# One-hot tables of the first expert choice in bf16, their sum as three additions, and the token table as two bf16 tables

## The chip, the cores and the metric

One core of a Trainium2 chip runs the whole program in one launch. The metric is the device time of one execution in microseconds, smaller is better; the time given for a kernel is the median of several executions. Engines are named as in the profile: PE (TensorE, matrix multiplications), PEld (its weight loads), DVE (VectorE), ACT (ScalarE), POOL (GpSimd), SP (the engine that issues most DMAs).

## The reference, cut to what matters

Two decoder layers over x of 16 sequences of 128 tokens of width 256; each layer is self-attention, cross-attention and a mixture of experts, with a layer norm behind each. The change touches the expert choice of the first layer's mixture:

```python
scores = sigmoid(x @ gate_w); scores_b = scores + bias          # 2048 tokens, 64 experts
group_scores = sum(top_k(scores_b by group of 8, 2)); keep 4 of 8 groups
topk_ids = top_k(masked scores_b, 6)                             # six experts per token
# tokens of an expert in order of their number, at most CAP = 48; the rest is dropped
buf = zeros(64, 49, 256).at[expert, slot].set(x[token])
out = (silu(buf @ w_gate) * (buf @ w_up)) @ w_down
y = sum over the six choices of weight * out[expert, slot]
```

So for each (expert, slot) the kernel needs the number of the token that sits there: a table of 64 x 48 numbers between 1 and 2048, or 0 for an empty slot.

## The kernel before, in words

The program is a row of stages: `front`, `experts`, `conv_attention`, `latent_attention`, `mixture`. Only `front` is touched. It runs self-attention (tiles A_), cross-attention (B_) and the choice of experts (C_) of the first layer as one software pipeline. A slot `s` of the pipeline works on four neighbouring sequences at once, each in another phase; within a slot the list `order` says what each engine issues, one after the other, and every engine walks through the same list. Engines wait for one another by counting semaphores (`Tally`), and DVE waits for its own results by `link`.

The choice works on groups of sequences, `GROUP_ROWS`: three of four sequences (0, 1, 2) and two of two (3, 4). One sequence's 128 tokens lie on the 128 partitions. Each group goes through 13 pieces, `choose(k, g)`, that the function `choice_plan` spreads over the "choose" steps of some slots. Pieces that matter here:

- k = 4: the six best experts of each token and their indices (`eidx`, `eidx_f`);
- k = 5: `onehot[token, row, choice, expert]`, an equality of a row 0..63 with the index, repeated 64 times;
- k = 6: `chosen`, the sum of the six one-hot rows, then running sums over rows (`earlier`). PE then counts with two matmuls (step "count") how many tokens of each expert come before;
- k = 7, 8, 10, 11: one-hot times score or slot, and sums over the experts; k = 11 ends with `spot[token, row, choice, place]`, the one-hot of the place 0..47;
- step "weigh" on ACT: `spot` times the token's number;
- step "table" on PE: for each row and choice, `onehot` (as weights, 64 wide) times weighed `spot` (48 columns), summed in `p_c[0:64, 0:48]`;
- k = 12: the group's table is added to `table`.

PE may not write p_c for the next sequence ("vB") before k = 12 has read it. Behind the last slot the table is turned on PE, cast to `token_at`, and the `experts` stage gathers by it. After sequence 15 has left the attention phases, groups 3 and 4 remain, and with them nothing else to do.

Of the kernel before, what the change touches and what calls it, by code (L numbers as in the profile page):

```python
# [15 lines left out]
P = 128  # L16
# [240 lines left out]
def front(nc, sems, const, x_in, wq, wk, wv, wo, ctx_in, wqT, wkT, wvT, bq, bk, bv, cross_mask,  # L257
# [22 lines left out]
    with ExitStack() as ctx:  # L280
# [75 lines left out]
        eidx = sb("C_eidx", [P, RB, 8], U32)  # L356
        eidx_f = sb("C_eidx_f", [P, RB, 8])
        onehot = sb("C_onehot", [P, RB, TOPK, E_MOE])
        picked = sb("C_picked", [P, RB, TOPK, E_MOE])
# [8 lines left out]
        place6 = sb("C_place6", [P, RB, TOPK])  # L368
        spot = sb("C_spot", [P, RB, TOPK, CAP])
# [93 lines left out]
        def _(dve):  # L463
# [3 lines left out]
            link(dve.memset(earlier[:, RB, :], 0.0))  # L467

# [14 lines left out]
            def choose(k, g):  # L483
# [45 lines left out]
                if k == 4:  # L529
                    apart(dve, const)  # L530
                    for n in range(R4):
                        ins = dve.max(etop[:, n, :], masked[:, n, :])
                    link(ins)
                    apart(dve, const)
                    for n in range(R4):
                        ins = dve.max_index(eidx[:, n, :], etop[:, n, :], masked[:, n, :])
                    link(ins)
                    link(dve.tensor_copy(eidx_f[:, 0:R4, :], eidx[:, 0:R4, :]))
                if k == 5:
                    tabled.wait(dve, g - 1)  # L540
                    link(dve.tensor_tensor(onehot[:, 0:R4, :, :],
                                           const["iota"][:, 0:E_MOE].unsqueeze(1).unsqueeze(1).to_broadcast(RE),
                                           eidx_f[:, 0:R4, 0:TOPK].unsqueeze(3).to_broadcast(RE), ALU.is_equal))
                if k == 6:
                    counted.wait(dve, g - 1)
                    with nc.allow_low_precision(reason="small counts are exact"):
                        dve.tensor_reduce(chosen[:, 0:R4, :], onehot[:, 0:R4, :, :].rearrange("p r k e -> p r e k"), AX.X,
                                          ALU.add).then_inc(chosen_ready.sem, 1)
# [26 lines left out]
                if k == 11:  # L575
# [4 lines left out]
                    tabled.wait(dve, g - 1)  # L580
                    dve.tensor_tensor(spot[:, 0:R4, :, :],
                                      const["iota"][:, 0:CAP].unsqueeze(1).unsqueeze(1).to_broadcast(RP),
# [8 lines left out]
                if k == 12:  # L591
                    tabled.wait(dve, g)
                    if g == 0:
                        ins = dve.tensor_copy(table[:, :], p_c[0:E_MOE, 0:CAP])
                    else:
                        ins = dve.tensor_tensor(table[:, :], table[:, :], p_c[0:E_MOE, 0:CAP], ALU.add)
                    ins.then_inc(table_read.sem, 1)
                    table_read.wait(dve, g)
# [86 lines left out]
            dve.tensor_scalar(table[:, :], table[:, :], 1.0, 0.0, ALU.subtract, ALU.max).then_inc(table_read.sem, 1)  # L685
# [38 lines left out]
        def _(act):  # L724
            act.wait_ge(s_ones, 2)

            def step(name, k, b):
# [70 lines left out]
                if name == "weigh":  # L798
                    for g in weigh_at[b]:
                        spots_ready.wait(act, g)  # L800
                        first, rows = GROUP_ROWS[g]
                        for n in range(rows):
                            ins = act.activation(spot[:, n, :, :], spot[:, n, :, :], ACT.Copy,
                                                 scale=const["token"][:, first + n:first + n + 1])
                        ins.then_inc(weighed.sem, 1)
# [15 lines left out]
        def _(pe):  # L821
# [6 lines left out]
            def step(name, k, b):  # L828
# [121 lines left out]
                if name == "table":  # L950
                    for g in table_at[b]:
# [4 lines left out]
                        for n, j in pairs:  # L956
                            ins = pe.matmul(p_c[0:E_MOE, 0:CAP], onehot[:, n, j, :], spot[:, n, j, :],
                                            start=((n, j) == pairs[0]), stop=((n, j) == pairs[-1]))
# [1564 lines left out]
```

## Time and profile before

| | us |
|---|---|
| median of 3 runs | 1922.43 (1920.88 to 1927.54) |
| the profiled execution | 1919.25, of it span 1917.5 |
| `front`, from the start to the last cast of `token_at` | 0 to 439.6 |
| its pipelined part, and the part behind sequence 15 | 40 to 402, and 402 to 441.6 |
| busy in the span: PE / PEld / DVE / ACT / POOL | 1647.3 / 1319.3 / 1080.8 / 833.2 / 581.6 |

A row of the timeline is: start in us from the span's start, duration in us, engine, line, operation, tile written<-tiles read, shapes, count; in brackets the engine's idle time before it and the instruction that ended it. A row that merges several instructions shows their total. A row of groups has count, busy us and mean ns of one instruction.

### The profile page before, as it was taken

Reading aid. Unit: us, or ns where it says so; the run is one execution under the profiler, and the core shown is the slowest. Engines: PE = TensorE matmul, PEld = TensorE weight load, DVE = VectorE, ACT = ScalarE, POOL = GpSimd, SP = SyncE. Lnnn points to the kernel's source line nnn. Section 1 sums busy time; section 2 is a strip of 40 time slices with the busy share of each in tenths; the row PEclk is TensorE's granted clock in tenths of the full one; section 3 lists DMA queues with packets and bytes.
Section 4 is the critical chain, followed back from the end, with each engine's and each line's share of the span. In section 5 each row is a group of like instructions: output and inputs, shape, how many; then the busy total and the mean of one; then the engine's idle time right before and its main releaser. Section 6 shows DMA issues by size and latency. Waiting matters only on the chain. (4 is left out here: it accounts for less than half of the span.)

```text
span 1917.5 us, 34955 instructions
## 1 busy us (share of the span) xinstructions
PE 1647.3 (86%) x10260; PEld 1319.3 (69%) x10260; DVE 1080.8 (56%) x2920; ACT 833.2 (43%) x2581; POOL 581.6 (30%) x676
## 2 busy tenths in 40 slices
PE   3988888735846999999999998799999979999998
PEld 1776666523425888788788887466666658888887
DVE  3357667673435654554465453266666646666665
ACT  2676657312312544444444443355565642222222
POOL 0010001005443554455355432133333322222221
PEclk9799889756977999999999999799999989999999
DMA  3011111006835112112211110111111100000000
GB/s 112 22 54 52 43 42 53 14 4 170 238 89 121 23 27 35 30 23 34 30 28 23 20 51 6 41 41 41 57 39 39 54 20 15 19 16 16 25 16 11
DMA packets 77700, 85.99 MB, mean 45 GB/s; under 512 B 17153, under 2 KB 64545, under 8 KB 77569
## 3 DMA queue, kind: packets, MB, share of 16 engines
q1 hardware_dynamic: 59680, 60.03, 10.8%
q0 software_dynamic: 7680, 19.41, 6.6%
q10 hardware_dynamic: 10208, 4.95, 1.1%
q8 instruction: 65, 1.06, 0.2%
q14 instruction: 67, 0.54, 0.1%
HBM read 72.82 MB, written 11.53 MB: 44 GB/s over the span
## 5 line engine op out<-in xcount | busy, mean ns | idle before, releaser
L1513 POOL TENSOR_TENSOR F_rot<-F_r_cos,F_r_sin 128x512 f32<-128x512 f32 x96 | 123.3, 1289 | 79.5 <-DVE F_r_sin L1609 79.5
L2267 ACT ACTIVATE H_hT_high<-H_h_masked 128x512 fp32r<-128x512 f32 (+1 forms) x80 | 45.5, 568 | 204.7 <-DVE H_h_masked L2345 200.2
L1370 PE MATMUL F_p_proj<-F_high,F_x_high 128*128 128x512 f32 x256 | 115.6, 452 | 20.1 <-ACT F_x_high L1457 11.6
L2281 POOL TENSOR_TENSOR H_gated<-H_gate,H_weight 128x512 f32<-128x512 f32 x64 | 67.4, 1054 | 193.2 <-ACT H_gate L2262 186.6
L1427 PE MATMUL F_p_y<-F_wo,F_oT 128*128 128x256 f32 x512 | 122.1, 382 | 0.2 <-ACT F_oT L1486 0.2
L1480 ACT ACTIVATE F_probs<-F_p_s,F_nmax 128x128 f32<-128x128 f32 x256 | 90.6, 368 | 38.9 <-DVE F_nmax L1614 38.7
L1501 POOL DMA_INDIRECT G_wo<-slot_y,F_rows_at x96 | 93.4, 973 | 43.4 <-issue 26.5
L1427 PEld LDWEIGHTS F_p_y<-F_wo,F_oT 128*128 128x128 f32 x512 | 94.2, 192 | 11.6 <-ACT F_oT L1486 0.5
L1370 PE MATMUL F_p_proj<-F_high,F_x_low 128*128 128x512 f32 x256 | 102.2, 399 | 0.0
L1370 PE MATMUL F_p_proj<-F_low,F_x_high 128*128 128x512 f32 x256 | 102.0, 398 | 0.0
L1961 ACT ACTIVATE G_probs<-G_p_s,G_nmax 128x128 f32<-128x128 f32 x256 | 90.4, 381 | 26.4 <-DVE G_nmax L2043 26.4
L1985 POOL TENSOR_TENSOR G_pn<-G_probs,G_rinv 128x512 f32<-128x512 f32 x64 | 66.5, 1040 | 111.6 <-DVE G_rinv L2048 111.6
L1623 DVE COPY F_pT<-F_p_t 128x512 f32<-128x512 f32 x64 | 44.0, 687 | 87.4 <-PE F_p_t L1410 87.4
L1606 DVE TENSOR_TENSOR F_r_cos<-F_p_proj,F_rope 128x512 f32<-128x512 f32 x96 | 65.5, 682 | 40.2 <-PE F_p_proj L1370 40.2
L2339 DVE TENSOR_TENSOR H_h<-H_p_u,H_gated 128x512 f32<-128x512 f32 x64 | 44.3, 692 | 73.2 <-POOL H_gated L2281 71.5
L1518 POOL TENSOR_TENSOR F_pn<-F_probs,F_rinv 128x512 f32<-128x512 f32 x64 | 69.5, 1087 | 49.6 <-DVE F_rinv L1619 49.5
L2232 PE MATMUL H_p_y<-H_high,H_hT_high 128*128 128x256 f32 x272 | 80.6, 296 | 0.0
L756 ACT ACTIVATE A_probs<-A_p_score,A_nmax 128x128 f32<-128x128 f32 x256 | 73.9, 396 | 15.0 <-DVE A_nmax L618 15.0
L881 PEld LDWEIGHTS A_p_o<-A_v_tok,A_pT 128*128 128x128 f32 x512 | 69.8, 208 | 10.2 <-ACT A_pT L762 9.0
L2232 PE MATMUL H_p_y<-H_low,H_hT_high 128*128 128x256 f32 x272 | 75.7, 278 | 0.0
L2232 PE MATMUL H_p_y<-H_high,H_hT_low 128*128 128x256 f32 x272 | 75.6, 278 | 0.0
L1370 PEld LDWEIGHTS F_p_proj<-F_high,F_x_high 128*128 128x128 f32 x256 | 49.4, 193 | 36.9 <-ACT F_x_high L1457 12.2
(355 smaller groups left out, 4739.0 us busy)
## 6 DMA issues: line engine op xcount, KB each, us to landing
D_w_gu<-L_w_gate_up SPq DMA_DIRECT2D x32, 384.0 KB, 5.2
G_wo<-L_w_experts SPq DMA_DIRECT2D x16, 408.0 KB, 3.5
D_w_d<-L_w_down SPq DMA_DIRECT2D x32, 192.0 KB, 6.5
D_raw_weights<-L_w_pack SPq DMA_DIRECT2D x16, 256.0 KB, 6.1
slot_y<-D_ys POOLq DMA_DIRECT2D x32, 96.0 KB, 5.2
A_xs<-x SPq DMA_DIRECT2D x16, 128.0 KB, 2.3
B_zs<-ctx SPq DMA_DIRECT2D x16, 128.0 KB, 2.2
rows<-B_z SPq DMA_DIRECT2D x16, 128.0 KB, 1.8
```

What stands on the lines that cost most here:

```text
L756: ins = act.activation(probs[:, k, g, :], bank(k)[:, g * P:(g + 1) * P], ACT.Exp, bias=nmax[:, k, g:g + 1])
L881: ins = pe.matmul(p_o[:, h * HC:(h + 1) * HC], pT[:, k % 2, g * P:(g + 1) * P], v_tok[:, two, h, :], start=True, stop=True)
L1370: ins = pe.matmul(p_proj[k % 2][:, :], x[:, t, :], w[:, t, k * U:(k + 1) * U], start=(n == 0), stop=(n == len(halves) - 1))
L1427: ins = pe.matmul(p_y[:, 0:D], oT[:, k % 2, j * P:(j + 1) * P], wo[:, h, :], start=(h == 0), stop=(h == NH - 1))
L1480: ins = act.activation(probs[:, k % 2, s], p_s[k % 2][:, s], ACT.Exp, bias=nmax[:, k % 2, j:j + 1], accum_out=sums[:, k % 2, j:j + 1])
L1501: pool.indirect_dma_start(out=rows[:, par % 2, j, :], out_offset=None, in_=slot_y, in_offset=bass.IndirectOffsetOnAxis(rows_at[:, par % 2, ...
L1513: pool.tensor_tensor(rot[:, k % 2, :], r_cos[:, k % 2, :], r_sin[:, k % 2, :], ALU.add)\
L1518: pool.tensor_tensor(pn[:, k % 2, :].rearrange("p (j t) -> p j t", j=4), probs[:, k % 2, :].rearrange("p (j t) -> p j t", j=4), rinv[:, k ...
L1961: ins = act.activation(probs[:, k % 2, s], p_s[k % 2][:, s], ACT.Exp, bias=nmax[:, k % 2, j:j + 1], accum_out=sums[:, k % 2, j:j + 1])
L1985: pool.tensor_tensor(pn[:, k % 2, :].rearrange("p (j t) -> p j t", j=4), probs[:, k % 2, :].rearrange("p (j t) -> p j t", j=4), rinv[:, k ...
L2232: ins = pe.matmul(p_y[:, 0:D], h_half[:, k % 2, j * P:(j + 1) * P], w[:, e, :], start=(e == 0 and w is wd_high and h_half is hT_high), sto ...
L2281: pool.tensor_tensor(gated[:, k % 2, :].rearrange("p (e f) -> p e f", e=4), gate[:, k % 2, :].rearrange("p (e f) -> p e f", e=4), weight[: ...
```

## The change

The comparison row 0..63, the indices, the one-hot matrices and `place6` get bf16 copies or become bf16. The sum over the six choices, one reduction that read with a stride, becomes an addition of choices 0..2 to 3..5 and two additions of the halves. The product `picked` stays f32 and moves into memory that is free by then. ACT no longer scales `spot` in place by the token's number in f32: it writes `token`, two bf16 tables side by side, one scaled by (number within the sequence + 1) and one by (sequence + 1). PE multiplies both with one bf16 matmul of 96 columns for each row and choice. Their two sums go to `halves`, and at the end one more instruction makes 128 x the second + the first. Two waits change with it: DVE's `spot` waits for the ACT step of the group before, and ACT waits for the table of the group before. No instruction changes its place in the order of an engine; each edit replaces or adds instructions where the old ones stood.

```diff
+        iota_b = sb("C_iota_b", [P, E_MOE], BF16)
+        eidx_b = sb("C_eidx_b", [P, RB, 8], BF16)
         eidx_f = sb("C_eidx_f", [P, RB, 8])
-        onehot = sb("C_onehot", [P, RB, TOPK, E_MOE])
-        picked = sb("C_picked", [P, RB, TOPK, E_MOE])
+        onehot = sb("C_onehot", [P, RB, TOPK, E_MOE], BF16)
+        pairs3 = sb("C_pairs3", [P, RB, TOPK // 2, E_MOE], BF16)
+        picked = w_raw[:, 0, :].rearrange("p (r k e) -> p r k e", r=RB, k=TOPK)
...
-        place6 = sb("C_place6", [P, RB, TOPK])
-        spot = sb("C_spot", [P, RB, TOPK, CAP])
+        place6 = sb("C_place6", [P, RB, TOPK], BF16)
+        spot = sb("C_spot", [P, RB, TOPK, CAP], BF16)
+        token = sb("C_token", [P, RB, TOPK, 2, CAP], BF16)
+        halves = sb("C_halves", [E_MOE, 2, CAP])
...
+            link(dve.tensor_copy(iota_b[:, :], const["iota"][:, 0:E_MOE]))
...
-                    link(dve.tensor_copy(eidx_f[:, 0:R4, :], eidx[:, 0:R4, :]))
+                    dve.tensor_copy(eidx_f[:, 0:R4, :], eidx[:, 0:R4, :])
+                    link(dve.tensor_copy(eidx_b[:, 0:R4, :], eidx[:, 0:R4, :]))
                 if k == 5:
                     tabled.wait(dve, g - 1)
                     link(dve.tensor_tensor(onehot[:, 0:R4, :, :],
-                                           const["iota"][:, 0:E_MOE].unsqueeze(1).unsqueeze(1).to_broadcast(RE),
-                                           eidx_f[:, 0:R4, 0:TOPK].unsqueeze(3).to_broadcast(RE), ALU.is_equal))
+                                           iota_b[:, :].unsqueeze(1).unsqueeze(1).to_broadcast(RE),
+                                           eidx_b[:, 0:R4, 0:TOPK].unsqueeze(3).to_broadcast(RE), ALU.is_equal))
                 if k == 6:
                     counted.wait(dve, g - 1)
                     with nc.allow_low_precision(reason="small counts are exact"):
-                        dve.tensor_reduce(chosen[:, 0:R4, :], onehot[:, 0:R4, :, :].rearrange("p r k e -> p r e k"), AX.X,
-                                          ALU.add).then_inc(chosen_ready.sem, 1)
+                        link(dve.tensor_tensor(pairs3[:, 0:R4, :, :], onehot[:, 0:R4, 0:TOPK // 2, :],
+                                               onehot[:, 0:R4, TOPK // 2:TOPK, :], ALU.add))
+                        link(dve.tensor_tensor(chosen[:, 0:R4, :], pairs3[:, 0:R4, 0, :], pairs3[:, 0:R4, 1, :], ALU.add))
+                        dve.tensor_tensor(chosen[:, 0:R4, :], chosen[:, 0:R4, :], pairs3[:, 0:R4, 2, :], ALU.add)\
+                           .then_inc(chosen_ready.sem, 1)
...
-                    tabled.wait(dve, g - 1)
+                    weighed.wait(dve, g - 1)
                     dve.tensor_tensor(spot[:, 0:R4, :, :],
-                                      const["iota"][:, 0:CAP].unsqueeze(1).unsqueeze(1).to_broadcast(RP),
+                                      iota_b[:, 0:CAP].unsqueeze(1).unsqueeze(1).to_broadcast(RP),
...
+                    sums = p_c[0:E_MOE, 0:2 * CAP].rearrange("p (a c) -> p a c", a=2)
                     if g == 0:
-                        ins = dve.tensor_copy(table[:, :], p_c[0:E_MOE, 0:CAP])
+                        ins = dve.tensor_copy(halves[:, :, :], sums)
                     else:
-                        ins = dve.tensor_tensor(table[:, :], table[:, :], p_c[0:E_MOE, 0:CAP], ALU.add)
+                        ins = dve.tensor_tensor(halves[:, :, :], halves[:, :, :], sums, ALU.add)
...
-            dve.tensor_scalar(table[:, :], table[:, :], 1.0, 0.0, ALU.subtract, ALU.max).then_inc(table_read.sem, 1)
+            link(dve.scalar_tensor_tensor(out=table[:, :], in0=halves[:, 1, :], scalar=float(P), in1=halves[:, 0, :],
+                                          op0=ALU.mult, op1=ALU.add))
+            dve.tensor_scalar(table[:, :], table[:, :], 1.0 + P, 0.0, ALU.subtract, ALU.max).then_inc(table_read.sem, 1)
...
                         spots_ready.wait(act, g)
+                        tabled.wait(act, g - 1)
                         first, rows = GROUP_ROWS[g]
+                        act.activation(token[:, 0:rows, :, 0, :].rearrange("p n k c -> p (n k) c"),
+                                       spot[:, 0:rows, :, :].rearrange("p n k c -> p (n k) c"), ACT.Copy,
+                                       scale=const["token"][:, 0:1])
                         for n in range(rows):
-                            ins = act.activation(spot[:, n, :, :], spot[:, n, :, :], ACT.Copy,
-                                                 scale=const["token"][:, first + n:first + n + 1])
+                            ins = act.activation(token[:, n, :, 1, :], spot[:, n, :, :], ACT.Copy,
+                                                 scale=float(first + n + 1))
                         ins.then_inc(weighed.sem, 1)
...
-                            ins = pe.matmul(p_c[0:E_MOE, 0:CAP], onehot[:, n, j, :], spot[:, n, j, :],
+                            ins = pe.matmul(p_c[0:E_MOE, 0:2 * CAP], onehot[:, n, j, :],
+                                            token[:, n, j, :, :].rearrange("p a c -> p (a c)"),
                                             start=((n, j) == pairs[0]), stop=((n, j) == pairs[-1]))
```

## Rows read from the trace of the kernel before

**Rows 1.** Windows: us, busy (instructions) by PE, PEld, DVE, ACT, POOL; PEclk, DMA, GB/s

```profile
40.00:402.00 362.00, 292.17 (x2159) 229.77 (x2154) 228.45 (x712) 220.76 (x629) 30.49 (x94) 0.86 0.12 37
402.00:441.60 39.60, 11.71 (x105) 10.48 (x104) 25.60 (x88) 2.14 (x5) 0.00 (x0) 0.54 0.00 1
```

**Rows 2.** Timeline around piece 6 of group 0

```profile
186.42 1.17 PE L864 MATMUL A_p_score<-A_kT,A_qT 16*128 16x128 f32 x32
187.03 2.81 DVE L547 TENSOR_REDUCE C_chosen<-C_onehot 128x256 bf16<-128x1536 f32 x1
...
189.76 0.16 DVE L549 COPY C_earlier<-C_earlier 128x64 bf16<-128x64 bf16 x1
...
190.75 1.28 DVE L618 TENSOR_REDUCE A_nmax<-A_p_score 128x4 f32<-128x512 f32 x2
191.47 1.14 ACT L756 ACTIVATE A_probs<-A_p_score,A_nmax 128x128 f32<-128x128 f32 x4 [2.65 <-DVE A_nmax L618]
```

**Rows 3.** Timeline behind piece 6 of group 2

```profile
363.09 1.03 PE L919 MATMUL B_p_b<-B_k,B_q 128*128 128x256 f32 x4
...
365.33 0.68 DVE L656 TENSOR_REDUCE B_nmax<-B_p_b 128x2 f32<-128x512 f32 x1
```

**Rows 4.** Groups of DVE instructions by shape, 0 to 441 us

```profile
L541 DVE TENSOR_TENSOR C_onehot<-const_iota,C_eidx_f 128x1536 f32<-128x1536 f32 x3 | 5.3, 1758 | 0.1
...
L552 DVE TENSOR_TENSOR C_earlier<-C_earlier,C_chosen 128x64 bf16<-128x64 bf16 x16 | 3.1, 192 | 0.5
...
L572 DVE TENSOR_TENSOR C_slot<-C_slot,C_full 128x256 f32<-128x256 f32 x3 | 1.3, 425 | 0.1
...
L518 DVE TENSOR_TENSOR C_geq<-const_iota,C_gidx_f 128x64 f32<-128x64 f32 x2 | 0.4, 224 | 0.1
```

**Rows 5.** Timeline: weigh, table and piece 12 of group 0

```profile
232.64 1.79 ACT L803 ACTIVATE C_spot<-C_spot,const_token 128x288 f32<-128x288 f32 x4
...
234.34 0.57 ACT L762 ACTIVATE A_pT<-A_p_t 128x512 f32<-128x512 f32 x1
...
234.97 1.10 PE L881 MATMUL A_p_o<-A_v_tok,A_pT 128*128 128x17 f32 x8 [1.52 <-ACT A_pT L762]
...
248.23 2.97 PE L957 MATMUL C_p_c<-C_spot,C_onehot 128*64 128x48 f32 x48 [0.36 <-issue]
251.31 0.20 DVE L594 COPY C_table<-C_p_c 64x48 f32<-64x48 f32 x1 [4.65 <-PE C_p_c L957]
```

**Rows 6.** Timeline from sequence 15's end to the finished table

```profile
393.79 2.08 PE L934 MATMUL B_p_b<-B_aT,B_vT 128*128 128x256 f32 x4 [1.07 <-ACT B_aT L796]
...
402.48 4.81 PE L957 MATMUL C_p_c<-C_spot,C_onehot 128*64 128x48 f32 x48 [0.36 <-issue]
...
407.32 0.96 DVE L541 TENSOR_TENSOR C_onehot<-const_iota,C_eidx_f 128x768 f32<-128x768 f32 x1 [7.53 <-PE C_p_c L957]
408.32 1.45 DVE L547 TENSOR_REDUCE C_chosen<-C_onehot 128x128 bf16<-128x768 f32 x1
...
434.30 0.96 ACT L803 ACTIVATE C_spot<-C_spot,const_token 128x288 f32<-128x288 f32 x2 [16.14 <-DVE C_spot L581]
...
435.31 2.79 PE L957 MATMUL C_p_c<-C_spot,C_onehot 128*64 128x48 f32 x24 [7.33 <-ACT C_spot L803]
438.21 0.20 DVE L596 TENSOR_TENSOR C_table<-C_table,C_p_c 64x48 f32<-64x48 f32 x1 [3.38 <-PE C_p_c L957]
```

**Rows 7.** Groups of ACT instructions by shape, 0 to 441 us

```profile
L741 ACT ACTIVATE A_q_tok<-A_p_score,A_xscale 128x512 f32<-128x512 f32 x16 | 10.9, 684 | 2.5 <-PE A_p_score L845 2.3
...
L744 ACT ACTIVATE A_v_tok<-A_p_score,A_xscale 128x256 f32<-128x256 f32 x16 | 7.5, 468 | 0.0
...
L803 ACT ACTIVATE C_spot<-C_spot,const_token 128x288 f32<-128x288 f32 x16 | 7.3, 521 | 31.0 <-DVE C_spot L581 31.0
...
L778 ACT ACTIVATE B_vT<-C_p_c 128x256 f32<-128x256 f32 x16 | 6.1, 384 | 23.8 <-PE C_p_c L911 23.8
```

**Rows 8.** Windows: the 5 us behind the wait of rows 2

```profile
190.00:195.00 5.00, 2.22 (x6) 1.53 (x7) 3.90 (x13) 2.94 (x10) 0.19 (x1) 0.65 0.01 3
```

## The prediction

> **What bounds the kernel now.** The whole page says PE is 86% busy, but the change lies in `front` alone, so I read stretches of that stage. The windows show two regimes [rows 1]. From 40 to 402 us PE is busy 292 of 362 us, with DVE and ACT near 60%: no engine is full, so what counts is which engine holds up the others at the places where the choice's pieces stand. From 402 to 441.6 us, behind the last sequence, the busy times of PE, DVE and ACT add up to 39.4 of 39.6 us: one instruction at a time, and each microsecond saved there is a microsecond of the kernel. So I went through the timeline at each touched piece and asked of each: who waits behind it? The experts' stage needs the finished table for its first gather, so what `front` saves moves everything behind it forward.
>
> **Piece 6, the sum over choices.** For four rows the reduction takes 2.73 us from its start to the next instruction's [rows 2], 1.8 ns per element, where an f32 two-input operation takes 1.04: (1758 - 425) ns over 1280 elements, and 0.16 us fixed [rows 4]. The additions have 768, 256 and 256 elements, all bf16. For their rate there is one row: 64 bf16 elements take 192 ns, 64 f32 elements 224 [rows 4]. The 32 ns less are half of 64 x 1.04, so bf16 runs at about 0.52 ns per element. That gives 0.56 + 0.29 + 0.29, with 0.06 for two links and 0.08 of overlap of the last one with its follower: 1.1 us, 1.6 less. At the f32 rate it would be 1.8, 0.95 less; these are the bounds. For two rows: 1.36 (1.45 less that overlap) becomes 0.8, 0.6 less [rows 6].
>
> Who waits: in group 0 the score matmuls end at 187.6, but DVE gets to their maximum only at 190.75, and ACT stands idle 2.65 us for it [rows 2]. So the 1.6 us are all on the path. Group 1 repeats this at 278 us. In group 2 the follower is the cross-attention maximum: its input is ready at 364.1, it starts at 365.3 [rows 3], so 1.1 of 1.6 us count, then PE is late next. Groups 3 and 4 lie in the serial part, 0.6 each. **Together -5.5** (at the f32 rate -3.2).
>
> **The table on PE.** Each f32 matmul is two instructions, 48 in a four-row group: 2.97 us, 60 ns each, in the pipelined part; 4.81 us, 98 ns, in group 2; 24 in 2.79 us in groups 3 and 4 [rows 5, 6]. The new one is one instruction with the same 64 weights and 96 columns. What sets the 60 ns? The mix matmuls have 128 weights and only 17 columns and take about 0.13 us each (8 in 1.10 us) [rows 5], twice the 60 ns for twice the weights. So the pace follows the width of the weights, and I keep it per instruction: half as many instructions. Group 0: 24 x 0.06 + 0.1 = 1.54, 1.4 less, and likewise group 1. Group 2: 24 x 0.098 + 0.2 = 2.5, 2.3 less. Group 4: 12 x 0.11 + 0.2 = 1.5, 1.3 less. Group 3's table runs beside DVE's pieces 0 to 4 of group 4: nothing. The bounds are 96 columns at 2.4 GHz, 40 ns (80 at 1.2 GHz), and no gain, one new instruction as dear as the two old. All four are on the path: in groups 0 and 1 DVE stands 4.65 us for the table and PE may not go on before DVE has read it [rows 5]; in group 2 DVE stands 7.53 us, in group 4 3.38 us [rows 6]. **Together -6.4** (0 to -8).
>
> A rule speaks for the middle and against the floor. The Trainium skill, "TensorE: Matmul & The Clock Gate", section "Weight-path perf modes", has fast weight loads only for 128 weights that are not fp32; ours are 64. By that rule the load keeps its pace as I assume; with fast loads the floor of 40 ns would come near and the sum would be about 1.5 us better.
>
> **The ACT step.** Now four activations of 288 elements take 1.79 us, two 0.96, so they overlap by about 0.09 [rows 5, 6]. An activation with a scale read from memory takes 684 ns for 512 elements and 468 for 256: 0.84 ns per element. Without such a scale 256 take 384 [rows 7]. The new step has one activation over the whole group, 1152 elements: 0.52 + 864 x 0.84 = 1.25 us, and four of 288 with a fixed scale, 0.41 each. With overlaps: 1.16 + 3 x 0.32 + 0.41 = 2.5 us, 0.7 more. Two rows: 0.67 + 0.32 + 0.41 = 1.4, 0.45 more. In groups 0 and 1 the copy of `pT` stands behind it, and PE already waits 1.52 us for that [rows 5]; in group 2 the copy of `aT` does, PE waits 1.07 [rows 6]. So 0.7 counts each time. In group 3 only the hidden table is later; in group 4 all 0.45 count. **Together +2.6.** bf16 output could be dearer; nothing in the rows says so (upper bound: every activation half as long again, +6).
>
> **Comparisons (pieces 5 and 11).** They become bf16, but one input repeats a single element along the innermost dimension. The nearest row in shape is the comparison itself, 1.04 ns per element [rows 4]; the row at the double rate has no repeated input. I take no gain. The bound is the double rate, a rival below. The Trainium skill, "Vector Engine (DVE) Microarchitecture Reference", section "5.1 Performance modes", says that one element read again and again as an input of a two-source op with 2-byte operands ran at the single rate; no run here shows it yet. The products of pieces 7 and 10 still read one f32 input and write f32: no change.
>
> **Small things.** The second cast of the indices is about 0.1 us, hidden everywhere except in group 4, where DVE is never idle before it. Piece 12 reads 96 columns in place of 48: +0.05, four times on the path. The additional instruction at the end, linked: 0.2 like the addition at 438.21 [rows 6]. The copy of the 0..63 row runs at the start while the weights load. The new waits are met long before: group g - 1 was weighed and tabled one slot or more ago. **Together +0.5.**
>
> **Sum:** -5.5 - 6.4 + 2.6 + 0.5 = -8.8 us. The profiled execution took 1919.25 (span 1917.5 and 1.75 around it), 3.2 below the median shown; so 1910.4 in its terms, and 1922.4 - 8.8 = 1913.6 for the median. Runs of this kernel differ by some 0.3% (5.8 us); that is what a measurement can tell from no change.
>
> **Rivals.**
> 1. The comparisons double their rate. Pieces 5 and 11 of groups 3 and 4 save 0.4 + 0.3 us each, group 2's piece 11 0.6, those of groups 0 and 1 0.3 each as far as they hold up DVE: 2.6 more, 1911.0. For it: all operands are 16 bit, as in the fast row. Against: the repeated input. 0.12.
> 2. PE gains nothing by bf16: a new instruction costs what the two old ones did. Then -2.4, 1920.0, no change to be told. For it: twice the columns. Against: the pace of the mix matmuls. 0.10.
> 3. The additions run at the f32 rate: -6.5, 1915.9, just faster. 0.07; one row of 64 elements is thin evidence for the double rate.
> 4. The clock gives more back. Behind the wait at 191 us PE was busy 2.22 of 5 us at a granted clock of 0.65 [rows 8]. With 1.6 us less of waiting in groups 0 and 1 the clock may stay up; two such stretches of 5 us at full clock would be worth up to 2 x 1.7 us. 1910.5. 0.10.
> 5. The other side: the clock takes it all. PE's wait behind the ACT step grows from 1.52 to 2.2 us in groups 0 and 1, near the size of the one at 191. Each further 5 us at 1.2 in place of 2.4 GHz costs up to 2.5 us. To eat 8.8 us takes four of them, and to be slower by 0.3% six, but only three such waits grow in the pipelined part. Six would give 1928.5 or so. 0.04.
> The forecast itself: 0.54; the rest (0.03) for no change by causes not seen.
>
> **Numbers.** Faster by over 0.3%: the forecast, rivals 1, 3 and 4, 0.83. Within: rival 2 and the rest, 0.13. Slower: 0.04. The range reaches from rival 1 with 2 us of rival 4, 1909, to rival 2, 1919.5.
>
> **What would show it.** Right: three DVE additions near 0.56, 0.29 and 0.29 us, and ACT's wait before its exponentials in group 0 near 1.0 in place of 2.65; 24 table matmuls in about 1.5 and 2.5 us; an ACT step of 2.5 us; comparisons still at 1.76 us; the last cast of `token_at` at about 431 in place of 439.6 us. Wrong: comparisons under 1 us (rival 1), table matmuls over 2.5 us at full clock (rival 2), or more windows of granted clock near 0.5 between 230 and 330 us (rival 5).

## The result, and the profile after

| | before | after |
|---|---|---|
| median (us) | 1919.48 of 15 runs (1910.93 to 1927.85) | 1908.10 of 15 runs (1898.90 to 1914.54) |
| profiled execution (us), span | 1919.25, 1917.5 | 1904.42, 1902.6 |
| last cast of `token_at` ends | 439.6 | 426.9 |
| busy: PE / PEld / DVE / ACT / POOL | 1647.3 / 1319.3 / 1080.8 / 833.2 / 581.6 | 1636.2 / 1309.0 / 1075.4 / 834.8 / 581.0 |

The ratio is 0.9942 [0.9922, 0.9962]: 11.1 us faster, between 7.3 and 15.0. The forecast was 1913.6, or 8.8 less. The time lies just below the range (1909 to 1919.5). Of the 5.5 us between forecast and time, 3.0 are the kernel before, whose median was 1922.43 over three runs and 1919.48 over fifteen. Taken off the first of the two medians, the measured gain would have given 1911.3, inside the range.

The pipelined part of [rows 1] in the profile of the changed kernel (windows), up to the last norm of sequence 15:

```profile
40.00:390.89 350.89, 287.85 (x2092) 225.41 (x2092) 221.68 (x717) 221.43 (x628) 30.50 (x94) 0.85 0.13 38
```

[rows 1] cut the trace before at 402 us, 2.6 us behind the start of that norm. To compare like with like, here is the part from the start of that norm (399.38 and 390.89 us) to the end of the last cast, before and then after (windows):

```profile
399.38:439.64 40.26, 13.39 (x110) 11.70 (x110) 25.64 (x87) 2.52 (x6) 0.00 (x0) 0.54 0.01 4
```
```profile
390.89:426.92 36.03, 7.43 (x62) 5.63 (x62) 24.80 (x93) 3.48 (x8) 0.00 (x0) 0.50 0.01 4
```

The serial stretch is 4.2 us shorter; PE gave up 6.0 us there, DVE 0.8, and ACT took 1.0 more.

Timeline around piece 6 of group 0 in the changed kernel, the answer to [rows 2]:

```profile
184.15 0.54 DVE L554 TENSOR_TENSOR C_pairs<-C_onehot 128x768 bf16<-128x768 bf16 x1
...
184.72 0.29 DVE L556 TENSOR_TENSOR C_chosen<-C_pairs 128x256 bf16<-128x256 bf16 x1
185.04 0.29 DVE L557 TENSOR_TENSOR C_chosen<-C_chosen,C_pairs 128x256 bf16<-128x256 bf16 x1
185.25 0.17 DVE L559 COPY C_earlier<-C_earlier 128x64 bf16<-128x64 bf16 x1
...
186.97 1.14 ACT L769 ACTIVATE A_probs<-A_p_score,A_nmax 128x128 f32<-128x128 f32 x4 [1.04 <-DVE A_nmax L629]
```

The piece takes 1.10 us (184.15 to 185.25) in place of 2.73, and ACT's wait falls from 2.65 to 1.04 us: all 1.6 us arrive at this wait. In group 2 the follower now waits for PE (timeline; in [rows 3] the same four matmuls took 1.03 us):

```profile
354.82 1.91 PE L936 MATMUL B_p_b<-B_k,B_q 128*128 128x256 f32 x4
...
356.77 0.69 DVE L667 TENSOR_REDUCE B_nmax<-B_p_b 128x2 f32<-128x512 f32 x1 [1.81 <-PE B_p_b L936]
```

That PE would be late next was forecast, but not by how much. The granted clock is 0.50 here (351 to 354 us), and from the start of piece 6 (352.76) to this row it takes 4.01 us, where it was 3.71 before: none of the 1.1 us arrives. In the two further executions of the changed kernel (e6, e10) it is 3.55 us, again with matmuls of 1.91, and 2.44 us with matmuls of 1.03; in the second execution of the kernel before (e5) 3.69. Of the ten executions that have the bf16 additions, three show matmuls of 1.03 us and 2.44 to 2.45 us, the other seven slower matmuls and 3.22 to 4.01 us. So group 2's share comes where PE has the full clock.

ACT step, table and piece 12 of group 0 (timeline of the changed kernel, the answer to [rows 5]):

```profile
229.02 1.24 ACT L816 ACTIVATE C_token<-C_spot,const_token 128x1152 bf16<-128x1152 bf16 x1
230.17 1.42 ACT L820 ACTIVATE C_token<-C_spot 128x288 bf16<-128x288 bf16 x4
...
232.12 1.18 PE L898 MATMUL A_p_o<-A_v_tok,A_pT 128*128 128x17 f32 x8 [2.30 <-ACT A_pT L775]
...
245.33 1.18 PE L974 MATMUL C_p_c<-C_token,C_onehot 128*64 128x96 bf16 x24 [0.36 <-issue]
246.62 0.25 DVE L605 COPY C_halves<-C_p_c 64x96 f32<-64x96 f32 x1 [2.86 <-PE C_p_c L974]
```

The ACT step is 2.57 us long (229.02 to 231.59), and PE waits 2.30 us behind it, 0.78 more than before. The 24 matmuls take 1.18 us, not the 1.54 I had: from their start to DVE's copy 1.29 us, before 3.08.

The part behind sequence 15, the answer to [rows 6] (timeline):

```profile
386.00 2.08 PE L951 MATMUL B_p_b<-B_aT,B_vT 128*128 128x256 f32 x4 [1.84 <-ACT B_aT L809]
...
388.69 0.48 DVE L681 SCALAR_TENSOR_TENSOR B_y<-B_p_b,B_bias,A_z 128x256 f32<-128x256 f32 x1
...
393.99 2.10 PE L974 MATMUL C_p_c<-C_token,C_onehot 128*64 128x96 bf16 x24 [0.36 <-issue]
396.13 0.96 DVE L548 TENSOR_TENSOR C_onehot<-C_iota_b,C_eidx_b 128x768 bf16<-128x768 bf16 x1 [4.83 <-PE C_p_c L974]
397.12 0.36 DVE L554 TENSOR_TENSOR C_pairs<-C_onehot 128x384 bf16<-128x384 bf16 x1
...
423.94 1.17 PE L974 MATMUL C_p_c<-C_token,C_onehot 128*64 128x96 bf16 x12 [7.80 <-ACT C_token L820]
425.21 0.25 DVE L607 TENSOR_TENSOR C_halves<-C_halves,C_p_c 64x96 f32<-64x96 f32 x1 [2.24 <-PE C_p_c L974]
425.49 0.20 DVE L696 SCALAR_TENSOR_TENSOR C_table<-C_halves 64x48 f32<-64x48 f32 x1
```

From a table's first matmul to DVE's next instruction: 2.14 us in place of 4.84 in group 2, and 1.27 in place of 2.90 in group 4. The first two rows hold something the prediction missed. PE waits 1.84 us for `aT`, 0.77 more than before. But its result is ready at 388.1, and DVE, with nothing idle before it, takes it at 388.69, since it is busy with the choice for group 3. In the trace before, too, the four matmuls ended at 395.87 and that row of DVE began at 397.17 (timeline of the kernel before):

```profile
396.96 0.18 DVE L538 CAST C_eidx_f<-C_eidx 128x16 f32<-128x16 uint32 x1
397.17 0.48 DVE L670 SCALAR_TENSOR_TENSOR B_y<-B_p_b,B_bias,A_z 128x256 f32<-128x256 f32 x1
```

There were 1.3 us in hand. The longer ACT step cost nothing here.

Groups of DVE instructions by shape in the changed kernel, the answer to [rows 4]:

```profile
L548 DVE TENSOR_TENSOR C_onehot<-C_iota_b,C_eidx_b 128x1536 bf16<-128x1536 bf16 x3 | 5.3, 1758 | 0.1
...
L591 DVE TENSOR_TENSOR C_spot<-C_iota_b,C_place 128x1152 bf16<-128x1152 bf16 x3 | 4.1, 1357 | 0.1
...
L554 DVE TENSOR_TENSOR C_pairs<-C_onehot 128x768 bf16<-128x768 bf16 x3 | 1.6, 545 | 0.0
```

The bf16 comparison takes the same 1758 ns as the f32 one, the bf16 addition 0.5 ns per element.

### The profile page after: what moved, and what is told of

Read it like the earlier page. It is cut to its first block and busy times, and to the rows that moved or that the text cites. A ratio compares the mean times of both kernels' runs of the same rounds, so it can differ in the third digit from the quotient of the medians.

```text
span 1902.6 us, 34789 instructions
## 1 busy us (share of the span) xinstructions
PE 1636.2 (86%) x10164; PEld 1309.0 (69%) x10164; DVE 1075.4 (57%) x2937; ACT 834.8 (44%) x2586; POOL 581.0 (31%) x676
## 5 line engine op out<-in xcount | busy, mean ns | idle before, releaser
L898 PE MATMUL A_p_o<-A_v_tok,A_pT 128*128 128x17 f32 x512 | 70.4, 271 | 7.6 <-ACT A_pT L775 7.1
```

The costliest lines, as they stand in the source:

```text
L898: ins = pe.matmul(p_o[:, h * HC:(h + 1) * HC], pT[:, k % 2, g * P:(g + 1) * P], v_tok[:, two, h, :], start=True, stop=True)
```

## The experiments

**Which part brings what.** The first undoes the additions alone, in the changed kernel:

```diff
-    link(dve.tensor_tensor(pairs3[:, 0:R4, :, :], onehot[:, 0:R4, 0:TOPK // 2, :],
-                           onehot[:, 0:R4, TOPK // 2:TOPK, :], ALU.add))
-    link(dve.tensor_tensor(chosen[:, 0:R4, :], pairs3[:, 0:R4, 0, :], pairs3[:, 0:R4, 1, :], ALU.add))
-    dve.tensor_tensor(chosen[:, 0:R4, :], chosen[:, 0:R4, :], pairs3[:, 0:R4, 2, :], ALU.add)\
-       .then_inc(chosen_ready.sem, 1)
+    dve.tensor_reduce(chosen[:, 0:R4, :], onehot[:, 0:R4, :, :].rearrange("p r k e -> p r e k"), AX.X,
+                      ALU.add).then_inc(chosen_ready.sem, 1)
```

> The changed kernel with one edit undone: the sum over six choices is again one reduction, now reading the bf16 one-hot. Theory A (the stride between neighbours is what made the reduction dear, 1.8 ns per element): it stays at 2.8 us for four rows and 1.45 for two, ACT waits about 2.65 us again in group 0, and the kernel is some 5 us slower than the changed one (about 0.997 of before). Rival B (the price came from 4-byte elements): about 1.75 us, so that most of the gain of piece 6 stays without the additions, and the kernel is within 2 us of the changed one.

Measured: 1919.52 us, ratio 0.999 [0.9964, 1.0015]. Its DVE groups by shape:

```profile
L554 DVE TENSOR_REDUCE C_chosen<-C_onehot 128x256 bf16<-128x1536 bf16 x3 | 8.4, 2797 | 0.0
```

The reduction over bf16 costs what it did over f32 (2802 ns): its price is not the width of the data. The change's own ratio is lower by 0.0048, some 9 us, where the rows give 5.5; the two intervals leave room for both.

The second gives the kernel before the additions alone, in f32:

```diff
-    dve.tensor_reduce(chosen[:, 0:R4, :], onehot[:, 0:R4, :, :].rearrange("p r k e -> p r e k"), AX.X,
-                      ALU.add).then_inc(chosen_ready.sem, 1)
+    pairs3 = w_raw[:, 0, 0:RB * 3 * E_MOE].rearrange("p (r k e) -> p r k e", r=RB, k=3)
+    link(dve.tensor_tensor(pairs3[:, 0:R4, :, :], onehot[:, 0:R4, 0:TOPK // 2, :],
+                           onehot[:, 0:R4, TOPK // 2:TOPK, :], ALU.add))
+    link(dve.tensor_tensor(chosen[:, 0:R4, :], pairs3[:, 0:R4, 0, :], pairs3[:, 0:R4, 1, :], ALU.add))
+    dve.tensor_tensor(chosen[:, 0:R4, :], chosen[:, 0:R4, :], pairs3[:, 0:R4, 2, :], ALU.add)\
+       .then_inc(chosen_ready.sem, 1)
```

> The kernel before with one edit: the sum over six choices is three additions, all else f32. Theory A (the additions gain twice, by the stride and by the 16-bit rate): 0.96, 0.42 and 0.42 us where the bf16 ones take 0.55, 0.29 and 0.29; 0.95 us less than the reduction in groups 0 and 1, of it all on the path; the kernel 3 us faster than before (0.9985). Rival B (f32 additions run as fast as bf16 ones): 0.56 us and 5 us faster.

Measured: 1915.34 us, ratio 0.9974 [0.9951, 0.9997]. DVE groups by shape, and ACT's wait in group 0:

```profile
L548 DVE TENSOR_TENSOR A_w_raw<-C_onehot 128x768 f32<-128x768 f32 x3 | 2.8, 946 | 0.0
...
L550 DVE TENSOR_TENSOR C_chosen<-A_w_raw 128x256 bf16<-128x256 f32 x3 | 1.3, 426 | 0.1
L551 DVE TENSOR_TENSOR C_chosen<-C_chosen,A_w_raw 128x256 bf16<-128x256 bf16 x3 | 1.3, 425 | 0.1
```
```profile
184.14 1.14 ACT L760 ACTIVATE A_probs<-A_p_score,A_nmax 128x128 f32<-128x128 f32 x4 [1.70 <-DVE A_nmax L622]
```

946 + 426 + 425 ns is the f32 bound of the prediction to the step, and the wait falls by the 0.95 us that it gave. The ratio stands for 5 us, where 3 were expected; its interval holds both. One f32 input is enough to keep an addition at the f32 rate: the third one reads one bf16 and one f32 tensor and still takes 425 ns, where two bf16 inputs take 290. Between 545 + 290 + 290 and these lies what bf16 brings in piece 6, 0.67 us in a four-row group.

**What sets the pace of the table's matmuls.** One kernel multiplies the first table alone (48 columns), so its output is not the reference's: the sequence of each token is lost. DVE copies and adds only this table there. The other writes both tables twice into `p_c` (192 columns), of which the second copy is not read.

```diff
-    pe.matmul(p_c[0:E_MOE, 0:2 * CAP], onehot[:, n, j, :], token[:, n, j, :, :].rearrange("p a c -> p (a c)"), ...
+    pe.matmul(p_c[0:E_MOE, 0:CAP], onehot[:, n, j, :], token[:, n, j, 0, :], ...          # 48 columns
+    pe.matmul(p_c[0:E_MOE, 0:4 * CAP], onehot[:, n, j, :],                                # 192 columns
+              token[:, n, j, :, :].rearrange("p a c -> p (a c)").unsqueeze(1).to_broadcast([P, 2, 2 * CAP]), ...
```

> The changed kernel, but PE multiplies only the first of the two token tables: 48 columns in place of 96 (the second table is left out, so all token numbers fall into sequence 0). Rival P (the pace is the width of the weights, as the prediction had it): 24 matmuls still take 1.18 us at full clock. Theory C (the pace is the columns): 24 x 0.02 + 0.2 = 0.7 us. Something between would be a floor by weights of that size.

> The changed kernel, but each table matmul moves its two tables twice, 192 columns, and the second copy is never read. Theory C (columns): 24 x 0.08 + 0.2 = 2.1 us at full clock and 24 x 0.16 + 0.2 = 4.0 at half. Rival P (weights, with room for more columns): well under 2.1.

Measured, one execution each: 1905.54 and 1912.12 us. The table's matmuls of groups 0 and 2 in the timeline with 48 columns, and with 192:

```profile
245.41 0.91 PE L975 MATMUL C_p_c<-C_token,C_onehot 128*64 128x48 bf16 x24 [0.36 <-issue]
393.64 1.45 PE L975 MATMUL C_p_c<-C_token,C_onehot 128*64 128x48 bf16 x24 [0.36 <-issue]
```
```profile
242.81 2.14 PE L974 MATMUL C_p_c<-C_token,C_onehot 128*64 128x192 bf16 x24 [0.36 <-issue]
395.61 4.02 PE L974 MATMUL C_p_c<-C_token,C_onehot 128*64 128x192 bf16 x24 [0.36 <-issue]
```

From 96 to 192 columns 24 matmuls take 0.96 us more in group 0 and 1.92 in group 2: 40 and 80 ns for 96 columns, exactly 2.4 and 1.2 columns per ns, and about 0.2 us once. So at 96 columns the columns alone set the pace. At 48 they would make 20 and 40 ns; with the 0.2 us taken off, the rows give 30 and 52. There another limit shows: the load of the 64 weights, or a price of each instruction whatever it does. These runs do not tell the two apart; they say that the load takes 30 and 52 ns at most. With f32 weights of the same number and 48 f32 columns an instruction took 58 ns at full clock (2.97 us less 0.2, over 48) and 108 at half (2.79 less 0.2, over the 24 of group 4; the 4.81 us of group 2 ran at a granted clock of 0.58). So the pace does not follow the number of weights alone, which is what the prediction had assumed. Whether the f32 weights or the f32 columns cost the rest is not shown, since both changed their type together.

**How much two equal programs differ.** Both kernels once more:

> The kernel before, unchanged, for a second trace. Theory G (the clock's falls differ from one execution to the next, with the same instructions): in the attention slots of 200 to 240 and 290 to 330 us the slot lengths and granted clocks differ by 1 us and more from those of the first trace, while pieces without clock falls agree within 0.05 us. Rival: every slot as before within 0.1 us, so that the 1.3 us that the changed kernel loses in the slot behind group 0's piece 6 come from the change.

> The changed kernel for a second trace. Theory G: slot lengths vary by 1 us and more where the clock falls; 24 table matmuls again 1.18 us at full clock, ACT's step 2.6 us. Rival: all slots as in the first trace.

> The changed kernel once more, on the chip of its neighbours in this list, to tell by what its time stands to the kernel before's on one chip. By the durations that the traces show (additions -5.5, table -8.1, ACT step +2.8, small things +0.5, together -10.3 us) the ratio should be 0.9946; by the forecast's sum of -8.8 us 0.9954; by the two medians of the first result 0.994. If something beyond the touched instructions gave time back, the ratio is under 0.993.

Measured: the kernel before 1921.74, the changed one 1911.86, one execution each; then the changed one 1907.12 us over 12 runs with ratio 0.9952 [0.9927, 0.9978], which cannot tell the sum by durations (0.9946) from the forecast's (0.9954). One program, two executions: windows of the changed kernel's first profile, and of its third (e10).

```profile
40.00:85.00 45.00, 40.33 (x258) 32.23 (x259) 17.16 (x47) 27.76 (x78) 2.60 (x10) 0.70 0.00 1
```
```profile
40.00:85.00 45.00, 37.44 (x290) 30.63 (x295) 17.91 (x48) 31.96 (x91) 3.08 (x10) 0.89 0.08 23
```

Between 40 and 85 us the clock was granted at 0.70 in one and 0.89 in the other, and the same instruction of the pipeline (the layer norm's statistics of the second sequence) started at 83.72 in the one and 77.48 in the other: 6 us apart before any touched piece of a group. So I compare two stretches that leave this out. From sequence 15's layer norm statistics (375.54 us before, 366.98 after) to the start of the last casts (439.25, 426.53), where the clock is low throughout, the two profiles of before take 63.71 and 64.03 us, the three of after 59.55, 59.58 and 59.59: 4.3 less, with hardly any spread. From the seventh slot to the last (layer norm statistics at 177.3 and 375.5 us in the trace before), with the touched pieces of groups 0 and 1 and piece 6 of group 2, before takes 198.2 and 204.4 and after 192.5, 193.9 and 197.5 us: 6.6 less on average, with a spread of 5 to 6 us between executions of one kernel.

Slot by slot (from the self-attention's layer norm statistics of one sequence to the next), the four slots that hold group 0's touched pieces show how such a difference comes about, in us (in the last column, what the measured terms give):

| slot holds | before, e5 | after, e6, e10 | terms |
|---|---|---|---|
| piece 6 | 22.46, 22.44 | 20.40, 20.42, 20.33 | -1.6 |
| nothing touched on the path | 21.93, 21.96 | 23.24, 23.26, 24.65 | 0 |
| the ACT step | 20.77, 20.76 | 21.49, 21.50, 22.51 | +0.8 |
| the table | 25.09, 25.09 | 22.44, 22.47, 23.37 | -1.8 |
| together | 90.25, 90.25 | 87.57, 87.65, 90.86 | -2.6 |

The second row is not in the prediction: 1.3 to 2.7 us are lost again right behind the piece that gained. Windows in that slot, the 5 us from 5.2 us behind its start on, before and after:

```profile
205.00:210.00 5.00, 3.59 (x24) 2.76 (x24) 2.32 (x6) 1.27 (x5) 0.00 (x0) 1.00 0.14 52
```
```profile
200.00:205.00 5.00, 3.59 (x15) 2.72 (x14) 1.18 (x3) 0.87 (x3) 0.00 (x0) 0.72 0.19 68
```

The granted clock is lower there, 0.72 in place of 1.00, in e6 too; in e10 it is 0.78 and then 0.50. The two executions of before agree within 0.03 us in these four slots, so here the first expectation above (differences of 1 us and more between 200 and 240 us) failed; they differ by 3 us in each of the two slots from 268 to 311 us. Whether the shorter piece 6 brings the clock down is not shown: the first experiment (e1), which keeps the reduction, has 25.59 us in the same slot.

**Can the ACT step leave PE's path?** One kernel issues it one slot later in two parts, the first table and row 0 behind "turn_x", the rest behind "turn_out", so that neither stands right ahead of the copy of `pT`. A second one also moves group 2's piece 11 and group 3's pieces 3 and 4.

```diff
-    (None, "choose", 2), (None, "weigh", 0)]
+    ..., (0, "turn_x", 0), (None, "weigh", 0), ..., (2, "turn_out", 0), (None, "weigh", 1), ...
-    for g in weigh_at[b]:
+    for g in weigh_at.get(b - 1, []):
...
-    ((3, 4, 5), (6,), (7, 8)), ((), (9, 10, 11), ()), ((), (12,), ())
+    ((3, 4, 5), (6,), (7, 8)), ((), (9, 10), (11,)), ((), (12,), ())      # second kernel only
-put(NB + 1, 3, ((), (), (0, 1, 2, 3, 4)))
-put(NB + 2, 3, ((5, 6), (9, 7, 8), (10, 11)))
+put(NB + 1, 3, ((), (), (0, 1, 2)))                                       # second kernel only
+put(NB + 2, 3, ((3, 4, 5, 6), (9, 7, 8), (10, 11)))                       # second kernel only
```

> The changed kernel with ACT's step moved from the end of a slot into the next one: the first table and row 0 behind the copy of xqT, where ACT idles 1.67 us, the other rows behind the copy of oqT, where it idles 0.92. Theory W (the step's whole length stands on the path in groups 0, 1 and 2): PE's wait before the mix matmuls falls from 2.30 us to some 0.2, 2.3 less in each of groups 0 and 1 and 1.2 less in group 2, with 0.3 lost each time in the new place: 5 us faster than the changed kernel, 0.9916 of before. Rival V (what waits there next, DVE or the clock, takes it back): within 1.5 us of the changed kernel.

> As the one before, and group 2's piece 11 behind the last softmax of the cross attention in place of ahead of it, and group 3's pieces 3 and 4 one slot later, where DVE idles 4.8 us for the table. Theory W: the last cross-attention maximum starts 2.8 us earlier, its norm some 2.5 earlier, so 2 to 3 us faster than the one before, 0.990 of before. Rival: DVE is the bound there whatever the order, no difference.

Measured: 1906.63 us, ratio 0.996 [0.9935, 0.9985], and 1904.26 us, ratio 0.9939 [0.9915, 0.9962]; neither told apart from the change's own (0.9942, and 0.9952 [0.9927, 0.9978] on this chip). The 5 us expected of the first did not come. PE's wait of 2.30 us is gone in both. Windows of the first of them around group 0, then of the changed kernel:

```profile
225.00:235.00 10.00, 9.07 (x82) 7.37 (x85) 8.23 (x22) 6.94 (x23) 0.39 (x2) 1.00 0.13 49
235.00:245.00 10.00, 7.79 (x41) 7.06 (x41) 6.29 (x14) 8.85 (x22) 1.56 (x4) 0.68 0.33 98
```
```profile
225.00:235.00 10.00, 7.45 (x68) 5.67 (x67) 5.71 (x20) 7.70 (x22) 0.38 (x2) 0.90 0.01 2
235.00:245.00 10.00, 8.50 (x58) 6.66 (x56) 6.64 (x14) 7.53 (x20) 1.55 (x4) 0.93 0.31 84
```

Without the wait PE is busy 9.07 of 10 us at the full clock, and in the next 10 us the clock is granted at 0.68 (0.58 in the second kernel). From the seventh to the last slot they take 197.2 and 194.2 us, no less than after. The slot of group 0's ACT step is shorter in both, 18.73 us in place of 21.49 to 22.51, and the next one longer, 26.40 and 28.05 in place of 22.44 to 23.37. In group 1 it is 18.73 in both in place of 21.40 to 22.52, and the next 26.07 and 21.10 in place of 20.44 to 21.31. So what the move gains is lost again in the next slot in three of four cases. That it is the clock which takes it fits, but one execution of the unchanged order (e10) also shows 0.66 between 225 and 235 us, so this is argued, not shown. The part that the second kernel moved out of the serial end is seen: DVE's wait for group 2's table falls from 4.83 to 2.55 us and the end takes 58.5 us, 1.1 less.

**Does the repeated element hold the comparison back?** One kernel gives `spot` the layout row, place, choice:

```diff
-    spot = sb("C_spot", [P, RB, TOPK, CAP], BF16)
+    iota_k = sb("C_iota_k", [P, CAP, TOPK], BF16)     # each place repeated six times
+    spot = sb("C_spot", [P, RB, CAP, TOPK], BF16)
-    iota_b[:, 0:CAP].unsqueeze(1).unsqueeze(1).to_broadcast(RP), place6[:, 0:R4, :].unsqueeze(3).to_broadcast(RP)
+    iota_k[:, :, :].unsqueeze(1).to_broadcast(RP), place6[:, 0:R4, :].unsqueeze(2).to_broadcast(RP)
```

> The changed kernel, but C_spot is laid out row, place, choice, and a copy of the row 0..47 that repeats each number six times stands in memory, so that no operand of this one bf16 comparison repeats an element along the innermost dimension. ACT reads C_spot with a stride and writes C_token as before. Theory S (the repeated element is what keeps the bf16 comparisons at the single rate): the comparison of a four-row group falls from 1357 ns to about 0.76 us (0.16 + 1152 x 0.52 ns), of a two-row group from 757 to about 0.46 us; that saves 0.3 us each in groups 3 and 4, 0.6 in group 2, and in groups 0 and 1 what of it holds up DVE; 1 to 2 us, a ratio of 0.9935 to 0.994 to the kernel before where the change had 0.994. Rival (an equality, or a 16-bit output of a comparison, has the single rate whatever its operands): 1357 and 757 ns again, the same time. ACT's activations keep 1239 and 426 ns; if the stride costs ACT, they grow and the time with them.

Measured: 1910.56 us, ratio 0.9968 [0.9942, 0.9994]. Groups by shape, DVE and then ACT:

```profile
L593 DVE TENSOR_TENSOR C_spot<-C_iota_k,C_place 128x1152 bf16<-128x1152 bf16 x3 | 2.3, 758 | 0.1
```
```profile
L821 ACT ACTIVATE C_token<-C_spot 128x288 bf16<-128x288 bf16 x16 | 8.0, 567 | 0.0
L818 ACT ACTIVATE C_token<-C_spot,const_token 128x1152 bf16<-128x1152 bf16 x3 | 5.5, 1821 | 0.0
L818 ACT ACTIVATE C_token<-C_spot,const_token 128x576 bf16<-128x576 bf16 x2 | 2.1, 1055 | 26.0 <-DVE C_spot L593 26.0
```

The same ACT groups in the changed kernel:

```profile
L820 ACT ACTIVATE C_token<-C_spot 128x288 bf16<-128x288 bf16 x16 | 5.8, 426 | 0.0
L816 ACT ACTIVATE C_token<-C_spot,const_token 128x1152 bf16<-128x1152 bf16 x3 | 3.7, 1239 | 0.0
L816 ACT ACTIVATE C_token<-C_spot,const_token 128x576 bf16<-128x576 bf16 x2 | 1.5, 774 | 27.1 <-DVE C_spot L591 27.1
```

758 ns in place of 1357: the double rate, and the comparison itself does not stand against it. The Trainium skill, "Vector Engine (DVE) Microarchitecture Reference", section "5.1 Performance modes", says that a 2-byte two-source op that reads one element again and again runs at the single rate; e9 beside the changed kernel agrees. But ACT now reads with a step of 12 bytes, and 288 elements cost 141 ns more, 1152 cost 582. From 576 to 1152 elements it takes 766 ns more, 1.33 ns per element, where it took 465, 0.81. ACT's step grows from 2.57 to 3.7 us, and PE's wait behind it in group 0 from 2.30 to 3.44. By the rows DVE's 0.6 us are more than given back; the ratio's interval overlaps that of the change (0.9952 [0.9927, 0.9978]) and does not decide it.

The last kernel moves the stride on to PE: `token` too is laid out row, table, place, choice, so that ACT reads and writes without a stride and the 96 columns lie 12 bytes apart.

```diff
-    token = sb("C_token", [P, RB, TOPK, 2, CAP], BF16)
+    token = sb("C_token", [P, RB, 2, CAP, TOPK], BF16)
-    token[:, n, j, :, :].rearrange("p a c -> p (a c)")
+    token[:, n, :, :, j].rearrange("p a c -> p (a c)")
```

> The kernel of e9 with the stride moved once more: C_token too is laid out row, table, place, choice, so that ACT reads and writes one element after the other again, and PE reads the 96 columns of a matmul with a step of six elements (12 bytes). Expected: the comparison stays at 758 and 458 ns, ACT's activations return from 1821 and 567 ns to 1239 and 426. Theory F (PE takes strided columns at the pace of contiguous ones): 24 matmuls in 1.18 us in group 0 and 2.10 us in group 2 as in the changed kernel; then 1.0 to 1.7 us of the comparison's gain stay, a ratio of 0.994 to 0.9945. Rival G (strided columns slow PE, as the stride slowed ACT by 0.51 ns per element): up to twice, 2.4 and 4.2 us, and the gain is gone, 0.9955 to 0.997.

Measured: 1917.24 us, ratio 1.0005 [0.998, 1.003]. The table's matmuls of groups 0 and 2 (timeline):

```profile
241.60 3.27 PE L975 MATMUL C_p_c<-C_token,C_onehot 128*64 128x96 bf16 x24 [0.70 <-issue]
402.06 3.27 PE L975 MATMUL C_p_c<-C_token,C_onehot 128*64 128x96 bf16 x24 [0.36 <-issue]
```

3.27 us in both, at a granted clock of 0.87 and 0.50, while contiguous columns took 1.18 and 2.10: less the 0.2 us, 1.33 ns per column, whatever the clock. Neither of the two theories had that: one expected no change, the other at most a doubling. ACT's activations are back at 426 and 1239 ns. The Trainium skill, "Advanced Engine Details and Errata", section "SBUF Cachelines", says that accesses which leave their 16-byte line each time are slower; with 12 bytes between elements three of four do, and e12 and e9 agree. By the rows this costs 2.1 us in groups 0 and 1 each, 1.2 in group 2 and 0.6 in group 4, 6.0 less at most 1.7 of the comparison: 4 to 5 us over the change. It measured 10 (1.0005 against 0.9952), with some 7 us to either side. In the part behind sequence 15's statistics the rows hold: 60.16 us in place of 59.59, where they give 0.5 more. The excess lies in the pipelined part, 207.8 us from the seventh to the last slot in its one profile in place of 192.5 to 197.5; the rest is open, and the profile shows the clock at 0.50 behind group 0's table (245 to 250 us) and from 340 to 350.

**Both later edits together**, the second kernel of the moved ACT step and the fast comparison:

> The two later edits together: the ACT step one slot later in two halves, group 2's and group 3's last pieces moved out of the part behind sequence 15, and the comparison of C_spot without a repeated element. If their gains in the part behind sequence 15 (the table's wait of DVE 4.83 to 2.55 us) and the comparison's 0.3 to 0.6 us add up, it runs 2 to 4 us below the changed kernel of this list, a ratio of 0.992 to 0.993 to the kernel before. Rival: what the moves gain there is lost in the pipelined part to PE's clock, as the windows of the earlier run with these moves suggest; then it equals the changed kernel, 0.994 to 0.995.

Measured: 1905.13 us, ratio 0.9899 [0.9865, 0.9933], beside the change's 0.9952 [0.9927, 0.9978] on the same chip. The medians are only 2.0 us apart, the profiled execution (1907.72) lies above the median, and the intervals touch: it is probably the fastest of these kernels, not certainly. Its end takes 57.7 us, 1.9 less than after; that part is plain. From the seventh to the last slot its one profile shows 200.6 us, no less than after, so what else makes the ratio so low stays open.

## Why the prediction was right, and where it was wrong

**Right.** The reading of the profile held: the places where an engine waits for a touched piece set the gain. Additions: 0.54, 0.29, 0.29 us (0.56, 0.29, 0.29 forecast), ACT's wait 1.04 (1.0), 0.57 less in the two-row groups: -4.4 outside group 2. Group 2's -1.1 is the exception: it measured +0.3, -0.15 and -1.3 us in the three executions, by PE's clock. ACT step: 2.57 us (2.5) and in group 4 0.49 more (0.45). Comparisons: no gain, for the reason given. Small things: +0.05 in piece 12 (0.25 for 0.20) and 0.24 for the additional instruction at the end.

**Wrong, and the largest error of my own: the table on PE.** The step that failed is "the pace follows the width of the weights, and I keep it per instruction: half as many instructions". I had 24 instructions at the old 60 and 98 ns; they took the floor of 40 and 80 ns that I had named and set aside, because bf16 weights of 64 load in 30 and 52 ns at most. From a table's start to DVE's next instruction the gain is 1.79 + 1.79 + 2.70 + 1.63 = 7.9 us, forecast 6.4. The inference from the mix matmuls was drawn between f32 rows; it said nothing of bf16. The Trainium skill's rule on fast weight loads ("TensorE: Matmul & The Clock Gate", section "Weight-path perf modes"), which I let speak for the middle, gives such loads to 128 weights only. The rows show that the load of 64 bf16 weights is hidden behind 96 columns all the same.

**Wrong: the ACT step in group 2.** "So 0.7 counts each time" took PE's wait of 1.07 us as the path. PE's result lay ready 1.3 us before DVE came for it; the 0.77 us vanished there. From the statistics of sequence 15 to group 2's table it is 26.94 us before and 27.01 after. The term is +2.05 (0.78 + 0.78 + 0.49) in place of +2.6.

The sum with the measured terms: -4.4 - 7.9 + 2.05 + 0.5 = -9.75 us, and group 2's piece 6, +0.3 to -1.3, makes it -9.4 to -11.0. The ratio says 11.1, with some 4 us to either side, so no gain by the clock (rival 4) is needed, and none is excluded; the three profiles of after differ more by the clock between them than that rival was worth. Rivals 1 to 3 are excluded by rows, rival 5, being slower, by the time. Something of its kind is there all the same: the slot behind group 0's piece 6 lost 1.3 to 2.7 us at a lower clock, and other slots gained. That the sum comes so near to the time is in part luck.

**The reference.** I counted from a median of three runs. That it would fall by 3 us with more of them was within its own spread (1920.88 to 1927.54 then, 1910.93 to 1927.85 now), and my lower bound left nothing for it.

## What to carry to other kernels

A wait in the trace is a price only if the one behind it waits too: follow a late result to the instruction that takes it, and look whether that one had an idle time. Carry the duration of an instruction over to another type only from a row of that type, or keep both ends in the sum: here one such pace was worth 1.5 us, most of the 2.3 between the forecast gain and the measured one. Compare two traces between the same two instructions, never between round times. And a layout that speeds up one engine hands its stride to the next: the comparison at the double rate won 0.6 us on DVE and lost 1.1 on ACT, or 2.1 on PE.

## What the runs showed of the hardware that I had not expected

- PE reads bf16 columns that lie 12 bytes apart at 1.33 ns each, 3.27 us for 24 matmuls of 96 columns at a granted clock of 0.87, 0.81 and 0.50 alike; without the stride 0.42 and 0.83 ns. ACT's pace with the same step is 1.33 ns per element too, in place of 0.81.
- A strided reduction of six elements takes 1.8 ns per element in bf16 (2797 ns for 1536) as in f32 (2802).
- An addition with one f32 and one bf16 input runs at the f32 rate (425 ns for 256 elements, 290 with two bf16 inputs).
- The granted clock between 40 and 85 us was 0.70 in one execution of the changed kernel and 0.89 in another, worth 6 us. The part behind sequence 15, at a low clock throughout, took 59.55 to 59.59 us in all three. Of its fifteen runs the four with the highest mean clock (0.935 and 0.936) took 1898.9 to 1904.5 us, the two with the lowest (0.926) 1912.8 and 1914.5.
